# A four-expert mixture: pairs of token tiles with stationary first-layer weights

### What does this kernel compute?

```python
EXPERTS, ROUNDS, FF, TOPK = 4, 4, 1024, 2
for r in range(ROUNDS):
    flat = cur.reshape(-1, 256)
    logits = flat @ Wg[r] + bg[r]
    vals, idx = jax.lax.top_k(logits, TOPK)
    w = jax.nn.softmax(vals, axis=-1)
    cw = jnp.sum(jax.nn.one_hot(idx, EXPERTS) * w[..., None], axis=1)
    hmid = jax.nn.gelu(jnp.einsum('nh,ehf->enf', flat, W1) + b1[:, None, :])
    y = jnp.einsum('enf,efh->enh', hmid, W2) + b2[:, None, :]
    cur = cur + jnp.einsum('ne,enh->nh', cw, y).reshape(cur.shape)
```

### What was edited?

Twenty of the 24 tiles of a phase are taken in ten pairs of one expert, and four are left as singles (`PAIRED` = 10, `UNITS` = 14). A unit goes in four pieces of 256 inner features instead of two halves of 512. For a pair, a block of 128 x 128 first weights is stationary and the pair's 256 rows are streamed, so that inner features come out on partitions: there is no turn of g, and the GELU takes the bias as a column of each partition, straight from PSUM. The block's weights are read from `staged`, where VectorE copies those of the expert that the register names. A single has the tile stationary as before; VectorE copies its result raw to SBUF, TensorE turns it back into PSUM, and the GELU with its bias follows there. The second layer is as before, 256 columns a matmul. Gating is spread over slots of one piece. `set_places` puts the pairs of the experts in front of their singles, with 31 steps for 18.

```diff
+PAIRED = (NW - EXPERTS) // 2
+UNITS = PAIRED + NW - 2 * PAIRED
+PIECES, PW = 4, FF // 4
...
-        ROWS_AT = 4
+        ROWS_AT = 8
         TURN_AT = ROWS_AT + 1
-        CHOOSE_AT, PLACE_AT = TURN_AT + GB, TURN_AT + GB + 2
+        CHOOSE_AT = TURN_AT + 2 * GB
+        COUNT_AT_SLOT, PLACE_AT = CHOOSE_AT + 3, CHOOSE_AT + 4
+        PIECE_F, PAIR = FT // PIECES, 2 * WIN
...
+            def hidden(u, p, ph, e):
+                q, s = ph * UNITS + u, u % 2
+                n = q * PIECES + p
+                if p == 0:
                     pe.wait_ge(x_lo_ok, q + 3)
+                pe.wait_ge(gelu_ok, n + 1)
+                if u < PAIRED:
+                    pe.wait_ge(staged_ok, ph * PIECES * PAIRED + PIECES * u + p + 1)
+                    for c in range(PIECE_F):
+                        for a in range(KC):
+                            for part, xs in ((0, 0), (0, 1), (1, 0)):
+                                mm = pe.matmul(ps[:, HID + p % 2, PAIR * c:PAIR * c + PAIR], staged[:, p % 2, part, a, 128 * c:128 * c + 128],
+                                               x_part[:, s, xs, a, :], start=(a == 0 and part == 0 and xs == 0),
+                                               stop=(a == KC - 1 and part == 1))
+                else:
+                    for a in range(KC):
+                        for part, xs in ((0, 0), (0, 1), (1, 0)):
+                            mm = pe.matmul(ps[:, HID + p % 2, 0:PW], x_part[:, s, xs, a, 0:WIN],
+                                           w1[part][:, ds(e, 1), a, PW * p:PW * p + PW].rearrange("p o f -> p (o f)"),
+                                           start=(a == 0 and part == 0 and xs == 0), stop=(a == KC - 1 and part == 1))
                 mm.then_inc(hid_mult, 1)
...
+            def turn_raw(u, p, ph):
+                pe.wait_ge(raw_ok, raw_count(u, p, ph))
+                for c in range(PIECE_F):
+                    mm = pe.transpose(ps[:, HID + p % 2, PW + 128 * c:PW + 128 * c + 128], g[:, p % 2, PW + 128 * c:PW + 128 * c + 128], ident[:])
+                mm.then_inc(raw_turned, 1)
...
+                        hidden(u, p, ph, e)
...
+                        if p >= 2:
+                            down(u, p - 2, q, e)
+                        elif u >= 1 or not is_at(q, 0):
+                            down(u - 1 if u else UNITS - 1, p + 2, q - 1, e_before)
+                        if u >= PAIRED:
+                            turn_raw(u, p, ph)
...
+            def gelu(u, p, ph):
+                q, width = ph * UNITS + u, WIN * windows_of(u)
+                n = q * PIECES + p
+                if p == 0:
+                    act.wait_ge(bias_ok, q + 1)
+                act.wait_ge(lo_ok, n + 1)
+                if u < PAIRED:
+                    act.wait_ge(hid_mult, n + 2 * PIECES + 1)
+                else:
+                    act.wait_ge(raw_turned, raw_count(u, p, ph))
+                at = 0 if u < PAIRED else PW
+                for c in range(PIECE_F):
+                    f = PIECE_F * p + c
+                    out = nc.scalar.activation(g[:, p % 2, width * c:width * c + width], ps[:, HID + p % 2, at + width * c:at + width * c + width],
+                                               ACT.Gelu_apprx_tanh, bias=bias[:, u % 2, f:f + 1])
+                out.then_inc(gelu_ok, 1)
...
+            def stage(u, p, q, e):
+                n = q * PIECES + p
+                v.wait_ge(hid_mult, n + 2 * PIECES - 1)
+                for part, w in enumerate(w1):
+                    ins = v.tensor_copy(staged[:, p % 2, part], w[:, ds(e, 1), :, PW * p:PW * p + PW].rearrange("p o k f -> p (o k) f"))
+                ins.then_inc(staged_ok, 1)
+
+            def keep_raw(p, q):
+                n = q * PIECES + p
+                v.wait_ge(hid_mult, n + 2 * PIECES + 1)
+                v.wait_ge(lo_ok, n + 1)
+                v.tensor_copy(g[:, p % 2, PW:], ps[:, HID + p % 2, 0:PW]).then_inc(raw_ok, 1)
...
+                        if p == 2 and u >= 1:
+                            keep_y(u - 1, 1 - s, q - 1, e_before, ph * (UNITS // 2) + (u - 1) // 2)
...
+                        if u >= PAIRED:
+                            keep_raw(p, q)
+                        if e_next is None and u < PAIRED and p + 1 < PIECES:
+                            stage(u, p + 1, q, e)
+                        elif e_next is not None and not PAIRED <= u + 1 < UNITS:
+                            stage((u + 1) % UNITS, 0, q + 1, e_next)
...
+                        if p >= 1:
+                            rest_g(u, p - 1, q)
...
+                        if 0 <= b < 2 * GB and b % 2 == 0:
+                            if is_at(ph, 0):
+                                normal_rows(other, b // 2)
                             else:
+                                add_rows(ex, other, b // 2)
+                        if rnd is not None and slot == CHOOSE_AT:
+                            parts = choose(ex, rnd)
+                        if rnd is not None and slot == PLACE_AT:
+                            parts = chain(set_places(ex, other), weigh(ex, other))
+                        next(parts, None)
```

More of the change, by code:

```diff
@@ L956, in recursive_mixture @@
         GB = GT // GU
-        ROWS_AT = 4
+        ROWS_AT = 8
         TURN_AT = ROWS_AT + 1
-        CHOOSE_AT, PLACE_AT = TURN_AT + GB, TURN_AT + GB + 2
-        HF, HALF = FT // 2, FF // 2
+        CHOOSE_AT = TURN_AT + 2 * GB
+        COUNT_AT_SLOT, PLACE_AT = CHOOSE_AT + 3, CHOOSE_AT + 4
+        PIECE_F, PAIR = FT // PIECES, 2 * WIN
         w_hi = sb("w_hi", [128, W1N + W2N], F32R)
[L963 to L969, removed]
+        x = sb("x", [WIN, 2, 2, D])
+        x_part = sb("x_part", [128, 2, 2, KC, PAIR], F32R)
+        g = sb("g", [128, 2, PIECE_F * PAIR])
+        g_hi, g_lo = sb("g_hi", [128, 2, PIECE_F * PAIR], F32R), sb("g_lo", [128, 2, PIECE_F * PAIR], F32R)
+        y = sb("y", [WIN, 2, 2, D])
+        b1, b2 = sb("b1", [128, EXPERTS, FT]), sb("b2", [WIN, EXPERTS, D])
+        bias = sb("bias", [128, 2, FT])
+        staged = sb("staged", [128, 2, 2, KC, PW], F32R)
         y_rows = sb("y_rows", [CHUNK, RING, 2, D])
@@ L1015, in recursive_mixture @@
         kept = y_rows[:].rearrange("p r k d -> p (r k) d")
[L1016 removed]
+        KEPT_AT = TURN_AT + 2 * GB
         KEPT_N = NT // GU
[L1018 removed]
+        assert KEPT_AT + 2 * KEPT_N < PIECES * UNITS
         def gate_slot(j):
@@ L1041, in all_phases, with entry_of, windows_of, rows_of @@
             phase(PHASES - 1, 1, None)
-        def slot_of(grp, w):
-            return 1 + grp * NW + w
+        def entry_of(grp, u):
+            return 1 + grp * UNITS + u
+        def windows_of(u):
+            return 2 if u < PAIRED else 1
+        def rows_of(halves, grp, u):
+            at = PAIR * u if u < PAIRED else PAIR * PAIRED + WIN * (u - PAIRED)
+            return halves[grp][at:at + WIN * windows_of(u), :].rearrange("(v p) d -> p v d", p=WIN)
+        def part_of(buf, u, s, part):
+            return buf[:, s, part, :, 0:WIN * windows_of(u)]
@@ L1047, in _, with raw_count, y_bank, turned_of @@
+        def raw_count(u, p, ph):
+            return ph * PIECES * (UNITS - PAIRED) + PIECES * (u - PAIRED) + p + 1
+        def y_bank(u, v):
+            return Y + (2 * min(u, PAIRED) + max(u - PAIRED, 0) + v) % Y_BANKS
+        def turned_of(u):
+            return ps[:, XT, :].rearrange("p (k t) -> p k t", k=KC)[:, :, 0:WIN * windows_of(u)]
         @block.sync
         def _(sp):
-            for dst, name in ((b1, "mo_b1"), (b2, "mo_b2")):
-                sp.dma_start(dst[:], io[name].broadcast_to([dst.shape[0]] + list(io[name].shape[1:]))).then_inc(bias_loaded, 16)
@@ L1060, in store @@
+            def store(s, q, grp, u):
                 sp.wait_ge(y_ok, q + 3)
-                sp.dma_start(window(y_sorted, grp, w), y[:, s, :]).then_inc(y_stored[s], 16)
+                sp.dma_start(rows_of(y_sorted, grp, u), y[:, s, 0:windows_of(u), :]).then_inc(y_stored[s], 16)
             def phase(ph, grp, rnd):
[L1064 to L1072, removed]
+                for u in range(UNITS):
+                    q, s = ph * UNITS + u, u % 2
+                    if u + 2 < UNITS:
+                        load(s, q + 2, grp, u + 2)
@@ new lines, in phase @@
+                    for p in range(PIECES):
+                        n = PIECES * u + p - KEPT_AT
+                        if is_last(ph) and n % 2 == 0 and 0 <= n < 2 * KEPT_N:
+                            n //= 2
+                            sp.wait_ge(row_ok, (PHASES + 1) * GT)
+                            wait_if(sp, kept_added, n - RING + 1)
+                            sp.dma_start(kept[:, n % RING * GU:n % RING * GU + GU, :], h_dram[:, n * GU:n * GU + GU, :]).then_inc(kept_loaded[n % RING], 16)
+                        if p == 2 and u >= 1:
+                            store(1 - s, q - 1, grp, u - 1)
+                        elif p == 2 and not is_at(q, 0):
+                            store(1 - s, q - 1, 1 - grp, UNITS - 1)
```

(261 more changed lines are left out.)

70 lines of the change are left out of this document (34 added, 36 removed).

### Where does the old version spend its time?

One profiled execution on the slowest core, in us unless ns is written; L12 is line 12 of the kernel. 1 busy time (PEld: TensorE's weight loads), 2 busy tenths in 40 slices (PEclk: granted clock), 3 DMA queues, 4 the chain that ended last, 5 costly groups with the idle time before them and its releaser, 6 DMA issues. The chain is left out here.

```text
span 2439.5 us, 48023 instructions
## 1 busy us (share of the span) xinstructions
PE 2103.6 (86%) x14540; PEld 1787.6 (73%) x14541; DVE 1400.0 (57%) x2766; ACT 867.6 (36%) x1753; POOL 729.4 (30%) x586
## 2 busy tenths in 40 slices
PE   3058862699999999999999999999988897799898
PEld 2054562598989988989988989989876664689754
DVE  8976775355565554565654655655656765453222
ACT  1023443233333333333333333333334452353232
POOL 6001103205314523523442352254106010226222
PEclk9578985799999999999999999999999998799999
DMA  2005442113213312322222232232223000005232
GB/s 78 1 2 169 116 157 94 47 36 85 68 51 85 83 53 68 86 58 72 74 75 62 66 84 62 61 86 73 73 68 114 1 2 1 5 16 192 98 114 81
DMA packets 168703, 171.86 MB, mean 70 GB/s; under 512 B 74909, under 2 KB 151557, under 8 KB 167069
## 3 DMA queue, kind: packets, MB, share of 16 engines
q1 hardware_dynamic: 89820, 115.17, 15.0%
q0 software_dynamic: 78656, 53.66, 9.2%
HBM read 93.64 MB, written 75.65 MB: 69 GB/s over the span
## 5 line engine op out<-in xcount | busy, mean ns | idle before, releaser
L1469 DVE TENSOR_TENSOR mo_g_lo<-mo_ps,mo_g_hi 128x512 fp32r<-128x512 f32 x384 | 265.6, 692 | 370.1 <-ACT mo_g_hi L1279 368.1
L1198 PE MATMUL mo_ps<-mo_w_hi,mo_g_hi 128*128 x1536 | 465.1, 303 | 7.5 <-DVE mo_y L1477 7.4
L1106 POOL DMA_INDIRECT mx_sorted<-h,mo_place x192 | 259.8, 1353 | 594.9 <-issue 478.9
L1198 PE MATMUL mo_ps<-mo_w_lo,mo_g_hi 128*128 x1536 | 433.2, 282 | 0.0
L1198 PE MATMUL mo_ps<-mo_w_hi,mo_g_lo 128*128 x1536 | 433.0, 282 | 0.0
L1274 ACT ACTIVATE mo_g<-mo_g 128x512 f32<-128x512 f32 x384 | 242.8, 632 | 533.7 <-DVE mo_g L1464 528.3
L1464 DVE TENSOR_TENSOR mo_g<-mo_ps,mo_b 128x512 f32<-128x512 f32 x384 | 265.0, 690 | 212.5 <-PE mo_ps L1180 199.3
L1118 POOL DMA_INDIRECT mo_y_rows<-my_sorted,mo_place x168 | 231.0, 1375 | 367.7 <-issue 286.2
L1180 PE MATMUL mo_ps<-mo_w_hi,mo_x_hi 128*128 x768 | 306.3, 399 | 7.4 <-issue 6.4
L1180 PE MATMUL mo_ps<-mo_w_hi,mo_x_lo 128*128 x768 | 305.2, 397 | 0.0
L1180 PE MATMUL mo_ps<-mo_w_lo,mo_x_hi 128*128 x768 | 301.9, 393 | 0.0
(11 more groups left out here) (397 smaller groups left out, 3272.9 us busy)
## 6 DMA issues: line engine op xcount, KB each, us to landing
mo_x<-mx_sorted SPq DMA_DIRECT2D x192, 128.0 KB
my_sorted<-mo_y SPq DMA_DIRECT2D x192, 128.0 KB
mo_w_lo<-in_mo_w_dram SPq DMA_DIRECT2D x4, 2048.0 KB, 18.9
mx_sorted<-la_zeros SPq DMA_DIRECT2D x2, 3072.0 KB, 15.1
x_sorted<-la_zeros SPq DMA_DIRECT2D x1, 4626.0 KB, 36.9
ex_x<-x_sorted SPq DMA_DIRECT2D x36, 128.5 KB, 2.1
h_sorted<-la_zeros SPq DMA_DIRECT2D x1, 4608.0 KB, 39.5
ex_h_rows<-h_sorted SPq DMA_DIRECT2D x36, 128.0 KB, 2.0
```

Source lines behind the costliest of these rows:

```text
L1106: gp.indirect_dma_start(x_sorted[grp], bass.IndirectOffsetOnAxis(ap=place[:, grp, k, t:t + 1].bitcast(U32), axis=0), row_of(grp, t), None) ...
L1198: mm = pe.matmul(ps[:, Y, 256 * s:256 * s + D], gs[:, hf, 128 * f:128 * f + 128], w2[part][:, ds(e, 1), HF * hf + f, :].rearrange("p o d - ...
L1469: v.tensor_tensor(g_lo[:, hf, :], ps[:, TURN + hf, :], g_hi[:, hf, :].bitcast(F32), ALU.subtract).then_inc(lo_ok, 1)
```

### What were the times without the change?

| | before |
|---|---|
| time, median of 3 runs | 2443.45 us (2439.33 to 2443.98) |
| time of the profiled execution | 2441.32 us |
| its span in the profile | 2439.5 us |
| TensorE busy, matmuls | 2103.6 us, 86% of the span |
| TensorE busy, weight loads | 1787.6 us, 73% |
| VectorE busy | 1400.0 us, 57% |
| ScalarE busy | 867.6 us, 36% |
| GpSimd busy | 729.4 us, 30% |
| granted TensorE clock, mean | 0.936 of full speed |
| mixture, first to last turn of a tile of x | 448.4 to 1806.1 us |

### Did it help?

New time over old: 0.9592, so faster.

The kernel takes 2343.39 us after the change (median of 4 runs, 2340.88 to 2344.81) for 2443.72 us before in the same comparison: a ratio of 0.9592, 95% interval 0.9576 to 0.9609, 100.3 us less. The profiled execution has a span of 2342.2 us. The next lines are from its page: busy time by engine, and groups of the matmuls, copies and indirect transfers that the change touches (line, engine, operation, shape and count; busy us and mean ns; idle time before and its releaser).

A forecast was written before the change was run, and what follows sets the result against it. The prediction took TensorE's rate of starting matmuls to bound the mixture. Pairs save 80 x 1.6 = 128 us, waits for VectorE's staged weights give back some 35 us; forecast 2350 us, range 2305 to 2410.

The forecast's parts named there:

- The main cause: In the mixture, TensorE's rate of starting matmuls is the limit; a pair drops two tiles' 16 turns of g, 1.72 us.
- 1.6 us a pair: TensorE in a pair: 11.9 us for two old tiles' 13.5, with hidden matmuls at the down-projection's rate; 128 us over 80 pairs.
- a single "gains nothing": Tiles left as singles keep their turns on TensorE, so they save no time: 0 us.
- VectorE gives 35 us back: Where rows are added and places chosen, TensorE waits for staged weights: 4 to 5 us a phase, some 35 us in all.
- The way to the other side: Late staging and a late scatter: TensorE waits over 18 us a phase, its clock falls, 2480 us; chance of slower 0.11.

### Why was the prediction right, and what cancelled?

The kernel took 2343.39 us for 2443.72 us before; 2350 us was predicted, in a range of 2305 to 2410.

**The main cause stood.** The prediction said that TensorE bounds the mixture and that the pairs save it the turns of the activated features. With four turns put back ahead of every piece of a pair (a unit, pair or single, goes in four pieces of 256 inner features) the kernel took 2485.71 us, 142.3 us more: the full price of the turns, 0.445 us for four, and more than the whole gain of 100.3 us. With this load back the changed kernel is slower than the kernel before, by 1.7%.

**The pair was sized a little short.** The prediction let the hidden matmuls of 256 columns go at the 0.119 us of the second layer and came to 13.5 - 11.9 = 1.6 us a pair, 128 us in all. Twelve take 1.36 us, 0.113 us each; two tiles took 13.46 us and a pair takes 11.63, so the saving is 1.83 us a pair, 146 us in all.

**The step that failed first: that a single "gains nothing" and loses nothing.** It loses. Four singles and their borders cost a phase 6.3 us over four old tiles (a phase falls from 24 x 6.73 + 9.0 = 170.5 us to 157.9 us, where 10 x 11.63 + 4 x 6.73 + 8.4 would be 151.6), 50 us over eight phases. The largest part of that is three register reads a phase: TensorE's queue reads the next expert's number behind a single's third piece, after a short turn that waits for VectorE, so the array has nothing queued, and the trace shows it idle there for 15.5 us in 22 waits of up to 1.5 us. With three of these reads a phase moved into the pairs these waits were gone, the kernel took 2324.03 us, 19.4 us less, and the third piece of a single fell from medians of 2.5 to 3.0 us to 1.77 us. Before, the same read stood behind six matmuls of 512 columns and cost nothing that the rhythm of 6.73 us shows. Of the rest, some 2.2 us a phase are the four pieces for two halves: the other pieces of 1.75 to 1.88 us make 7.3 us a single, for 6.73. About 1.1 us is the border to the next phase, where the last single's third and fourth pieces take 2.2 and 2.5 us. These two were read from the trace and not tried alone. With two pairs a phase turned into four singles the kernel took 2413.93 us: each undone pair costs 4.4 us, where the prediction's prices (two old tiles less a pair, 13.5 - 11.9) give 1.6 us.

**The step that failed second: that VectorE gives 35 us back.** The prediction took 4 to 5 us a phase in which TensorE waits for staged weights, a figure that no run shows. The trace has 5.2 us of such waits in the whole mixture: four of about 0.5 us where a phase begins, and three, 3.2 us together, in the last phase, each behind a wait of VectorE for rows that GpSimd gathers (0.95, 2.46 and 1.80 us). Without the staging of the low part of the weights, 320 copies fewer, the kernel took 2342.19 us, 1.2 us less than with it, which the runs don't separate. The copies took 0.505 and 0.430 us, inside the predicted half to all of 0.69 us; the failure was to let a slot of VectorE that is longer than TensorE's stop TensorE. Where rows are added, TensorE's own pieces of a pair are longer too, up to 4.03 us for 2.80, with the turns and products of the gate among them; the last phase has no gate. Where places are chosen, the pieces grow by some 0.7 us a phase in all. All of gating adds 8.4 us to a phase, for 9.0 before.

On the copies, the Trainium skill, page "VectorE: DVE Perf Modes", section "Mode 2×_2P — use both read ports for one tensor", says that a float32 copy from SBUF to SBUF runs at twice the rate of an operation with two tensor inputs. The trace agrees in part: a copy of 512 columns took 430 to 505 ns, and a subtraction of 512 columns with two inputs 684 ns, a factor of 1.35 to 1.6 in whole durations, not 2.

**The sum.** 146 us saved in the pairs, 50 lost in the singles, 5 gained in the gating: 101 us, for 100.3 measured. Predicted were 128 - 35 = 93 us. The loss was put on the wrong engine, and the pairs' gain was 18 us too small, so that the forecast of 2350 us comes within 7 us of the measured time is in part luck.

**The way to the other side did not come.** The prediction feared a scatter that ends after the next phase wants its first tile. In the mixture TensorE waited for a load of x once, for 52.9 us, ahead of the first tile of all, as before the change (50.5 us), and not once for the first unit of a later phase; the granted clock in a steady stretch stayed at 0.99, that of 2.4 GHz, with TensorE busy for 180 of 190 us.

### What carries over to other kernels?

Where one engine sets the rhythm, count what leaves it and multiply; here putting the instructions back alone gave their whole price. Then look at what the short, odd units cost, and not only at the common one: here a register read in TensorE's queue showed nowhere behind six queued matmuls of 512 columns, and left the array idle for up to 1.5 us behind a short turn that waits on a semaphore. A gap whose two rows name different causes, one of them "issue", was here the sign of such work in the queue.

### What did the runs show that was not expected?

A register read can hold TensorE's queue for most of a microsecond: in the gap looked at, the read and the operations on the register behind it took 0.87 us, 0.59 of it the read (1071.07 to 1071.94 us in the trace). The read is not of one length. Over the mixture it took 0.30 to 1.41 us, with a median of 0.58 us near GpSimd's indirect transfers (during one or up to 1.5 us behind it) and 0.31 us elsewhere; why was not tried. Moving three reads a phase took off 19.4 us of 2343, the largest gain that a run found, and the releaser that the matmul's row named, ScalarE, was not the cause.

GpSimd's indirect transfers became longer to issue: 1.353 to 1.404 us for a scatter and 1.375 to 1.508 us for a gather, with 640 SBUF copies more on VectorE. The Trainium skill, page "SBUF — State Buffer", section "🔬 SBUF: two separate sides", says that VectorE and GpSimd share a port pair, and that whichever starts first, a VectorE copy in a two-port mode or a GpSimd operation, locks it for the whole instruction. The runs bear on it only weakly: with 320 of the copies gone a gather took 1.483 us, so most of the lengthening stayed, and with eight pairs for ten, and fewer copies, 1.519 us. What lengthens the issues stays open. Its cost is small at most: TensorE waited for no load of x behind the first, and the waits for gathered rows in the last phase reach it with 3.2 us.
